# Second attention: the 32x32 blocks and their inverses are turned by VectorE, and the heads are dealt anew to the partitions

## The edit

- The products that turn the diagonal blocks in (256 in a batch) and those that turn the inverses back (256 in a batch, in two halves) leave PE. In their place stand two transpositions of DVE for each batch, each over 128x1024 elements in SBUF, that turn every square of 32x32 within its own 32 partitions.
- Such a transposition keeps data within its 32 partitions, so the heads are dealt to partitions anew: head h goes to quarter h // 2 % 4, place 2 (h // 8) + h % 2, and GpSimd's copies into dg now write the quarter of the head.
- The blocks are scaled in SBUF, in place, by two instructions. The copies of the inverses out of PSUM go.
- The factors s come by 16 products to a batch in place of 20, and DVE turns one square of 32x32 in each quarter for the second form of them.
- The inversion stands one step later (steps 12 to 23 of a batch in place of 11 to 22). The solve keeps its steps.

```diff
-        dg = tmp("dg", [P, 4, HN // 4, TPB, BLOCK], F32)
+        dg = tmp("dg", [P, P // BLOCK, HN // 4, TPB, BLOCK], F32)
...
-        s_of_block = lambda b: s_rows[:, b % 2, 0:BLOCK]
-        share = lambda b: s_rows[:, b % 2, BLOCK:].rearrange("p (q i t) -> p q i t", q=P // BLOCK, i=HN // 4)
+        s_of_block = lambda b: s_rows[:, b % 2, 0, :]
+        share = lambda b: s_rows[:, b % 2, 1, :].rearrange("p (q i t) -> p q i t", q=P // BLOCK, i=HN // 4)
...
         parts = lambda b: range(2) if b == B - 1 else range(1)
         done_by = lambda b: 2 // len(parts(b))
-        heads_of = lambda b, part: range(HN * part // len(parts(b)), HN * (part + 1) // len(parts(b)))
+
+        quarter_of, place_of = lambda h: h // 2 % 4, lambda h: 2 * (h // 8) + h % 2
+        places = lambda b, part: range(HN // 4 * part // len(parts(b)), HN // 4 * (part + 1) // len(parts(b)))
+        heads_of = lambda b, part: [8 * (i // 2) + 2 * g + i % 2 for i in places(b, part) for g in range(4)]
         bank_of = lambda part: 4 if part else 6
         solved = lambda b, s, part: 2 * (8 * b + s - 1) + (part + 1) * done_by(b)
 
         rest_solved = lambda b, s, part: 2 * (7 * b + s - 1) + (part + 1) * done_by(b)
-        quarter = lambda h: slice(BLOCK * (h % 4), BLOCK * (h % 4 + 1))
+        quarter = lambda h: slice(BLOCK * quarter_of(h), BLOCK * (quarter_of(h) + 1))
...
-        FACTORS, TURN_S, S_IN, TURN_BLOCKS, SCALE_BLOCKS = 9, 9, 10, (9, 10), (10, 11)
-        HALVES = {11: range(0, 4), 12: range(4, 8), 13: range(8, 12), 14: range(12, 15)}
-        REST = {16: STEPS[0:1], 17: STEPS[1:2] + STEPS[4:5], 18: STEPS[2:4], 19: STEPS[5:6], 20: STEPS[6:7], 21: STEPS[7:8],
-                22: STEPS[8:9]}
-        TURN_INVERSE, OUT_INVERSE = (19, 23), (20, 23)
+        FACTORS, TURN_S, TURN_BLOCKS, S_IN, SCALE_BLOCKS = 9, 10, 10, 11, 11
+        HALVES = {12: range(0, 4), 13: range(4, 8), 14: range(8, 12), 15: range(12, 15)}
+        REST = {17: STEPS[0:1], 18: STEPS[1:2] + STEPS[4:5], 19: STEPS[2:4], 20: STEPS[5:6], 21: STEPS[6:7], 22: STEPS[7:8],
+                23: STEPS[8:9]}
+        TURN_INVERSE = 23
         SOLVE = {24 + s: s for s in range(BLOCKS1)}
...
-        LEFT = (range(0, 6), range(6, HB))
-        of_bank = lambda bank, at, rows, n: k.ps[:, bank, at:at + rows * n].rearrange("p (n r) -> p n r", r=n)
-        lower_turned = of_bank(7, 2 * BLOCK, HB, HB)
-        left_turned = of_bank(7, 2 * BLOCK + HB * HB, len(LEFT[0]), BLOCK), of_bank(7, 0, len(LEFT[1]), BLOCK)
-        inverse_turned = of_bank(6, 0, HB, BLOCK), of_bank(7, 0, HB, BLOCK)
...
-                        pool.wait_ge(blk_turned, 2 * b)
+                        pool.wait_ge(blk_turned, b)
                     for q in range(P // BLOCK):
                         for t in range(TPB):
                             col = (2 * P if t else 0) + BLOCK * q
-                            rows = slice(BLOCK * q, BLOCK * (q + 1))
-                            pool.tensor_copy(dg[rows, head % 4:head % 4 + 2, head // 4, t, :], e[rows, at % 2, :, col:col + BLOCK])\
+                            first = place_of(head)
+                            pool.tensor_copy(dg[quarter(head), q, first:first + 2, t, :],
+                                             e[BLOCK * q:BLOCK * (q + 1), at % 2, :, col:col + BLOCK])\
...
                     s = s_by_quarter[:, b % 2, :, :, :]
-                    for q in range(P // BLOCK):
-                        rows = slice(BLOCK * q, BLOCK * (q + 1))
-                        pe.matmul(k.ps[rows, 7, 0:BLOCK], s.rearrange("p g i t -> p (g i t)"), k.ident[:, rows], start=True,
-                                  stop=True, skip_group_check=True)
+                    n = HN // 4 * TPB
                     for q in range(P // BLOCK):
                         for g in range(4):
-                            n = HN // 4 * TPB
-                            last = pe.matmul(k.ps[BLOCK * g:BLOCK * (g + 1), 7, BLOCK + n * q:BLOCK + n * (q + 1)],
+                            last = pe.matmul(k.ps[BLOCK * g:BLOCK * (g + 1), 7, n * q:n * (q + 1)],
                                              k.ident[:, BLOCK * q:BLOCK * (q + 1)], s[:, g, :, :].rearrange("p i t -> p (i t)"),
                                              start=True, stop=True, skip_group_check=True)
                     last.then_inc(s_turn, 1)
-
-                def turn_blocks(b, part):
-
-                    if part == 0:
-                        pe.wait_ge(diag_out, 8 * (HN // 2) * (b + 1))
-                    else:
-                        pe.wait_ge(scaled, 2 * b + 1)
-                    columns = dg[:].rearrange("p g i t c -> p c (g i t)")
-                    quarters = [slice(BLOCK * q, BLOCK * (q + 1)) for q in range(P // BLOCK)]
-                    for c in range(HB, BLOCK) if part == 0 else ():
-                        for rows in quarters:
-                            pe.matmul(lower_turned[rows, c - HB, :], columns[:, c, :], k.ident[:, rows.start + HB:rows.stop],
-                                      start=True, stop=True, skip_group_check=True)
-                    for n, c in enumerate(LEFT[part]):
-                        for rows in quarters:
-                            last = pe.matmul(left_turned[part][rows, n, :], columns[:, c, :], k.ident[:, rows], start=True,
-                                             stop=True, skip_group_check=True)
-                    last.then_inc(blk_turned, 1)
-
-                def turn_inverse(b, half):
-
-                    if half == 0:
-                        pe.wait_ge(d_done, b + 1)
-                        if b >= 1:
-                            pe.wait_ge(den_out, b)
-                            pe.wait_ge(u_out, 16 * b)
-                    else:
-                        pe.wait_ge(inverted, b + 1)
-                        if b >= 1:
-                            pe.wait_ge(added, b)
-                    rows_of = inv.rearrange("p c r -> p r c")
-                    blocks = k.ident[:].rearrange("p (q g i t) -> p g i t q", q=P // BLOCK, g=4, i=HN // 4)
-                    for r in range(HB):
-                        for g in range(4):
-                            last = pe.matmul(inverse_turned[half][BLOCK * g:BLOCK * (g + 1), r, :], rows_of[:, HB * half + r, :],
-                                             blocks[:, g, :, :, :], start=True, stop=True, skip_group_check=True)
-                    last.then_inc(inv_turned, 1)
...
-                        pe.wait_ge(xt_set, 2 * (b + 1))
+                        pe.wait_ge(xt_set, b + 1)
...
                     for h in heads_of(b, part):
-                        right = rhs[quarter(h), h // 4, :] if s else vq[quarter(h), 0, TPB * b, h // 4, :]
-                        last = pe.matmul(k.ps[quarter(h), bank_of(part), 256 + h // 4 * HD:256 + (h // 4 + 1) * HD],
-                                         xt[b % 2][quarter(h), h // 4, s, :], right, start=True, stop=True,
+                        right = rhs[quarter(h), place_of(h), :] if s else vq[quarter(h), 0, TPB * b, place_of(h), :]
+                        last = pe.matmul(k.ps[quarter(h), bank_of(part), 256 + place_of(h) * HD:256 + (place_of(h) + 1) * HD],
+                                         xt[b % 2][quarter(h), place_of(h), s // 4, s % 4, :], right, start=True, stop=True,
                                          skip_group_check=True)
...
-                            pe.wait_ge(scaled, 2 * (b + 2))
+                            pe.wait_ge(s_in, b + 2)
...
                         turn_den(due(step, TURN_DEN))
                     if due(step, TURN_S) >= 0:
                         turn_s(due(step, TURN_S))
-                    for half in range(2):
-                        if due(step, TURN_BLOCKS[half]) >= 0:
-                            turn_blocks(due(step, TURN_BLOCKS[half]), half)
-                    for half in range(2):
-                        if due(step, TURN_INVERSE[half]) >= 0:
-                            turn_inverse(due(step, TURN_INVERSE[half]), half)
...
-                    s = srow[:, b, :, :]
+                    s = srow[:]
                     link(dve.tensor_tensor(s, rden[:], beta[:, TPB * b:TPB * (b + 1), :].rearrange("p t h -> p h t"),
-                                           ALU.mult))
-                    link(dve.tensor_tensor(s, s, not_first[:].rearrange("p (a t) -> p a t", a=1).broadcast_to([P, HN, TPB]),
                                            ALU.mult))
                     if b >= 2:
                         dve.wait_ge(s_turn, b - 1)
-                    dve.tensor_copy(s_by_quarter[:, b % 2, :, :, :], s.rearrange("p (i g) t -> p g i t", g=4))\
-                       .then_inc(s_ready, 1)
+                    by_quarter = lambda x: x.rearrange("p (a g e) -> p g a e", a=2, g=4)
+                    dve.tensor_tensor(s_by_quarter[:, b % 2, :, :, :].rearrange("p g (a c) t -> p g a (c t)", c=2),
+                                      by_quarter(s.rearrange("p h t -> p (h t)")),
```

(101 more changed lines are left out.)

## The program it belongs to

```python
q, k = rope(h @ Wq), rope(h @ Wk)          # per head: (256, 16)
v, beta = h @ Wv, h @ Wb + bb
s = where(i > j, k k^T / 4, -inf)          # strictly lower
L = softmax(s) * beta                      # row i scaled by beta_i
u = solve_triangular(I + L, v, lower=True)
o = softmax(causal(q k^T / 4)) @ u
x = x + o @ Wo
```

## Where the time went without the edit

| what | value |
|---|---|
| median of 3 runs | 1057.15 us |
| the profiled execution | 1055.92 us |
| its span | 1054.2 us |
| PE busy | 837.7 us (79%) |
| DVE busy | 643.6 us (61%) |
| ACT busy | 414.6 us (39%) |
| POOL busy | 309.9 us (29%) |
| mean granted clock of PE, of full speed | 0.885 |

### One profiled run, no edit

How to read it: one execution, slowest core, us unless ns; L and a number is a source line. 1 busy time by engine, 2 the same in 40 slices (tenths; PEclk the granted TensorE clock), 3 DMA queues, 4 the chain that set the end, 5 groups by cost and what they waited for, 6 DMA issues and landing times. The chain is left out here.

```text
span 1054.2 us, 24502 instructions
## 1 busy us (share of the span) xinstructions
PE 837.7 (79%) x9046; PEld 597.9 (57%) x9059; DVE 643.6 (61%) x1625; ACT 414.6 (39%) x1146; POOL 309.9 (29%) x535
## 2 busy tenths in 40 slices
PE   7899513999999999937777788897885613999997
PEld 4799413566666666626555676675664403555554
DVE  3478497344444445216435667676587496888887
ACT  2433121233333333313577555565440043544443
POOL 0200100345544444424436334153000000344441
PEclk9999765899999999977899899997867656999999
DMA  4000181266646542231944205000000031234441
GB/s 151 6 2 1 47 264 44 62 184 151 153 110 145 121 84 47 46 71 43 140 107 63 30 4 92 3 4 2 3 3 2 3 109 60 90 121 133 119 129 45
DMA packets 65130, 78.92 MB, mean 75 GB/s; under 512 B 20838, under 2 KB 54758, under 8 KB 64774
## 3 DMA queue, kind: packets, MB, share of 16 engines
q1 hardware_dynamic: 56006, 64.83, 23.6%
q0 software_dynamic: 9024, 12.71, 7.0%
HBM read 57.66 MB, written 11.74 MB: 66 GB/s over the span
## 5 line engine op out<-in xcount | busy, mean ns | idle before, releaser
L873 PE MATMUL ps<-e_w,e_xgt 128*128 x376 | 159.8, 549 | 1.4 <-ACT e_xgt L924 1.4
L1618 ACT ACTIVATE a_e<-ps,a_nmax 128x128 f32<-128x128 f32 (+1 forms) x256 | 104.4, 423 | 110.9 <-DVE a_nmax L1664 110.8
L1664 DVE TENSOR_REDUCE a_nmax<-ps 128x2 f32<-128x256 f32 (+1 forms) x128 | 65.3, 551 | 80.4 <-PE ps L1432 78.3
L1931 POOL TENSOR_TENSOR e_wb<-e_staged,one 128x768 bf16<-128x768 f32 x44 | 64.5, 1466 | 128.9 <-PE ps L2023 128.9
L822 POOL DMA_INDIRECT e_total<-e_y,e_ids x47 | 74.5, 1586 | 74.4 <-ACT e_y L941 37.9
L873 PEld LDWEIGHTS ps<-e_w,e_xgt 128*128 128x128 f32 x376 | 68.8, 193 | 41.0 <-issue 38.7
L1027 DVE COPY e_id_back<-ps 128x2 f32<-128x2 f32 x47 | 7.5, 159 | 136.2 <-PE ps L852 136.2
L894 PE MATMUL ps<-e_w,e_ht 128*128 x376 | 89.5, 381 | 1.3 <-ACT e_ht L933 0.8
L814 POOL DMA_INDIRECT e_xg<-e_rows,e_ids x47 | 50.6, 1076 | 134.3 <-DVE e_ids L1030 132.8
L2070 ACT ACTIVATE e_sg<-ps 128x512 bf16<-128x512 f32 x96 | 57.3, 597 | 76.7 <-PE ps L2040 65.5
L1444 PE MATMUL ps<-ident,a_e 128*128 128x128 f32 x384 | 61.5, 302 | 28.6 <-ACT a_et L1641 27.6
(11 more groups left out here) (281 smaller groups left out, 1737.1 us busy)
## 6 DMA issues: line engine op xcount, KB each, us to landing
e_staged<-in_e_w SPq DMA_DIRECT2D x48, 384.0 KB, 3.0
a_lt<-a_et SPq DMA_DIRECT2D x54, 128.0 KB, 5.6
e_w<-in_e_gate SPq DMA_DIRECT2D x16, 384.0 KB, 3.6
e_w<-in_e_up SPq DMA_DIRECT2D x16, 384.0 KB, 5.0
e_w<-in_e_down SPq DMA_DIRECT2D x16, 384.0 KB, 5.0
a_lt<-a_dqk SPq DMA_DIRECT2D x18, 128.0 KB, 4.8
x<-in_x SPq DMA_DIRECT2D x1, 1024.0 KB, 8.8
e_w<-in_e_gate SPq DMA_DIRECT2D x16, 64.0 KB, 3.6
```

The costliest lines, as they stand in the source:

```text
L873: last = pe.matmul(k.ps[:, 2 * (b % 2) + m, 0:H0], xgt[:, b % 2, c, :], w[:, bass.ds(expert_of[b] % W0RING, 1), at:at + H0].rearrange("p a ...
L1618: last = act.activation(e[:, at % 2, i, cols], bank[:, cols], ACT.Exp, bias=nmax[:, kind, head + i, t:t + 1], accum_out=den[:, kind, b % 2 ...
L1664: dve.tensor_reduce(nmax[:, kind, head:head + 2, t], pair[:, :, cols], AX.X, ALU.max, negate=True)\
L1931: pool.tensor_tensor(self.w[:, j, :], self.staged[:, j, :], self.k.one[:].broadcast_to([P, WCOLS]), ALU.mult)\
```

## A guess before measuring

No engine is full; a loop of scores, maxima, exponentials and transpositions bounds the kernel, and PE's work between pairs holds all others. 49 - 16 = 33 us; 1057 - 33 = 1024 us, between 1006 and 1044.

## Measured

Faster: a run takes 2.8% less time than it did.

The changed kernel takes 1028.51 us (median of 4 runs, 1026.90 to 1029.66); the kernel before took 1057.82 us beside it (4 runs). The ratio is 0.9724, with a 95% interval from 0.9683 to 0.9765: 29 us faster, inside the range that was forecast. The span of the profiled execution goes from 1054.2 to 1025.1 us.

The account below looks back on a forecast made before the run.

Parts of the forecast that it names:

- a wait of 5.57 us on ACT: Loop of pairs, while a batch's blocks are turned: ACT idle until maxima come whose scores queued behind PE's products.
- 49 us on the path: PE's turning of blocks and inverses: of 52.2 us removed, all but one 3.3 us half of inverses lie on the path.
- 16 us for DVE: DVE's eight new transpositions of 128x1024, two a batch, 2.0 us each, between two maxima, counted in full on the path.
- the strided row: Nearest profile row with strided operands: 1488 ns for 768 elements of a partition, 1.94 ns each; it priced DVE's transpositions.
- The sum: Gain forecast for the kernel: 49 - 16 = 33 us, with DVE's dropped copies and the scaling left out as a reserve.
- The clock: PE's clock in the loop: if all 64 steps ran at the lower level, 42 us come back, kernel about 1066 us.

## Afterwards

### Why the prediction was right

**The cause.** The kernel became 29 us faster because products of PE that turned blocks and inverses, 52.2 us in the groups of the kernel before, no longer stand between the scores of one pair and the next, where they held DVE, ACT and GpSimd too. The loop of the 64 pairs went from 264.5 to 233.6 us, and ACT's wait for the maxima from 110.8 to 79.4 us. Putting back the blocks' products alone cost 19 us of the gain; in that profiled execution the loop and ACT's wait both grew by 18.1 us. Putting back the inverses' alone cost 8 us, which is not clear of the noise (between 1033.75 and 1047.29 us over its runs), so their share stays rough. Each of these runs also gave DVE its old work back; none changed PE's products alone. The prediction read the cause from a wait of 5.57 us on ACT behind the products, and it held; after the change that wait was 2.46 us.

**49 us on the path.** The products were counted at their full time. Where the blocks of the first batch are turned (steps 9 to 15) more came back than that: 9.6 us for 6.5 us of products, since PE had also waited between the two parts for DVE to scale the first (1.60 us in the timeline before). For the second and third batch, in the same steps of the batch, only 1.8 and 2.7 us came. For the inverses, counted at 3.3 us a half, the steps up to the solve of the first batch (15 to 25) gained 7.3 us, 2.07 of it a standstill of PE in the middle of the turn; those of the second batch lost 0.6 us, 2.1 us of lower clock in one step among them, and those of the third gained about 2 us. The term is wrong as a uniform one, and no run measured it as a whole.

**16 us for DVE.** The eight transpositions took 17.2 us (2075 and 2213 ns each), against 2.0 us each from the strided row: a good size. That they stand on the path in full holds roughly for the inverses (the steps in which they are turned took 5.6 us, those ahead of them 3.0 to 3.1; a second transposition made them 2.2 to 2.3 us longer), and not for the blocks of the first batch (2.9 us, as the neighbours). At the margin it holds and more: every transposition made twice cost 23 us for 17.2 us of work, and PE ran at a lower clock as well (0.74 in the loop, from 0.83). The sum left out what went from DVE: the copies of the inverses, eight of 1.03 us, and 2.7 us of the scaling, which no longer reads PSUM. DVE's busy time rose by 6 us in all.

**The clock.** This is the term that the sum lacked, though the prediction named it as its rival, with 42 us if all steps fell to the lower of the two levels (1.2 instead of 2.4 GHz). It read the lower level from six transpositions that took 1.51 us instead of 0.85, after 2.05 us of idleness; those 2.05 us stood just before the group that still took 0.85 us, and the 1.51 us came with the next group. The clock did fall, but not everywhere: in the two stretches with a solve beside the pairs that had 1.00 before (steps 25 to 31 and 41 to 47), to 0.66 and 0.75; over the loop from 0.87 to 0.83. With small extra products on PE, there and in the steps ahead, the clock was 1.00 in both stretches, they took 22.0 instead of 25.0 and 23.7 us, the loop 221.3 instead of 233.6 us, and the kernel 1014.35 us, ratio 0.9554 against 0.9724. So about 5 us in these two stretches were given back by the change itself (24.97 + 23.72 - 22.03 - 21.98), and some 2 us more in step 36, where the output projection took 1.99 us before the change and 3.78 us after it; the rest of the 12.3 us by which the extra products shortened the loop lies mostly where the kernel before had a lower clock too (the last batch at 0.67, the same projection in step 52). The same products placed only ahead of the solve changed nothing that the times can tell: the clock fell later, within the solve.

The Trainium skill's page "TensorE: Matmul & The Clock Gate", Part 1, says that the throttled level is the default and that activity releases it. The traces agree: fewer products in the stretch, 582 for 846, came with 0.66 for 1.00, and 632 of them, with the extra ones, with 1.00 again. The number alone does not settle it: with 679 the clock was 0.93.

In this attention the gain was 33.1 us (30.8 in the loop, 2.3 behind it), the 33 us of the sum, and that is partly luck. The sum left out the relief of DVE (11 us of copies and scaling) and of the waits between parts, which would have made it more, and the clock, which took about 7 us of it back; how much of DVE's relief lay on the path no run shows. The kernel gained 29 us because 3.4 us were lost behind this attention, in code that was not touched, at a granted clock of 0.55 instead of 0.63, and 0.7 us ahead of the loop.

### What to carry to other kernels

Small products that one engine makes between two turns of a loop can hold every engine of the loop. Moving them to an engine with time to spare paid here though that engine got more work: 52.2 us of products left PE, DVE's busy time rose by 6 us, and the loop got 30.8 us shorter. How much of their time comes back differs from place to place (9.6 and 1.8 us for the same 6.5 us of products). Before counting what leaves PE as gain, look at the granted clock of the stretch it leaves: what stays may run slower. Then a few products with unused results can be worth more than they cost; their number has to be measured (10 and 6 in a step of the solve were good, 18 and 12 were too many).

### What the runs showed of the hardware that was not expected

- DVE's transposition of 128x1024 float32, with strided operands, took 2.03 to 2.16 ns for an element of a partition, where a dense product of two tensors took 1.24 (949 ns for 768) and a strided one 1.94. The Trainium skill's "Vector Engine (DVE) Microarchitecture Reference", section 3.8, says that the transposing array sustains one element per cycle and lane; no run here shows that rate. The strided product is near the price of the transposition, so the strides may set it more than the turning does, but no run took them apart.
- PE's product stream stood still in the middle of a turn, waiting for nothing that the profile shows: 2.07 us before the change, and 3.45 us with the inverses put back on PE. After the change the only such gap of over 0.7 us in the loop is 1.65 us, and it ends when DVE's transposition does. Part of what the inverses cost on PE may be this; it was not tried by itself.
- An extra wait on DVE costs more than its length in this loop: 17.2 us added there made 23 us, and in the profiled executions 14.9 us added within the loop made 25 us of it.
